# LSTM on one core: ScalarE issues the first loads, bank 0 is rescaled before Wh's low halves, two engines store the last step

### What is the reference?

```python
xW = jnp.einsum('ntd,dg->ntg', x, Wx) + b            # x (32, 128, 512), Wx (512, 2048)
def step(carry, xw_t):
    prev_h, prev_c = carry
    a = xw_t + prev_h @ Wh                           # Wh (512, 2048)
    i = sigmoid(a[:, :H]); f = sigmoid(a[:, H:2*H])
    o = sigmoid(a[:, 2*H:3*H]); g = tanh(a[:, 3*H:])
    next_c = f * prev_c + i * g
    next_h = o * tanh(next_c)
    return (next_h, next_c), next_h
out = x + swapaxes(scan(step, (h0, 0), swapaxes(xW, 0, 1)), 0, 1)
```

### What does the change do?

ScalarE issues the loads of x's first chunk and of h0, ahead of all else that it does; SyncE starts with Wx's blocks, and the second chunk of x goes out after the third block. `fix(0)` moves from behind to ahead of the low halves of Wh's blocks 0 to 2. In the last chunk the store is split into three steps and one, where it was two and two, and of the last step's four DMAs SyncE issues two and ScalarE the other two.

```diff
-                parts = 2 if known(i) and chunk_of(i, k) == NCH - 1 else 1
-                for r in range(parts):
-                    a, b = CH * r // parts, CH * (r + 1) // parts
+                ends = known(i) and chunk_of(i, k) == NCH - 1
+                for a, b in ((0, CH - 1), (CH - 1, CH)) if ends else ((0, CH),):
                     sp.wait_ge(out_ready, CH * chunk_of(i, k) + b)
-                    for j in range(J):
+                    for j in range(J // 2 if ends and b == CH else J):
                         sp.dma_start(out_units[chunk_of(i, k), j, :, a:b, :],
                                      out_buf[Q * j:Q * j + Q, k % 2, a:b, :]).then_inc(out_stored[k % 2], 16)
...
-            load_x(0, 0)
             for m in range(M):
                 sp.dma_start(wx_raw[:, m, :], wx_rows[m, :, :]).then_inc(wx_in[m], 16)
-                if m == 0:
-                    for j in range(J):
-                        sp.dma_start(h0_in[Q * j:Q * j + Q, :], h0_rows[j, :, :]).then_inc(h0_loaded, 16)
-                if m == 1:
+                if m == 2:
                     load_x(0, 1)
...
+            for j in range(J):
+                act.dma_start(x_raw[Q * j:Q * j + Q, 0, :, :], x_units[0, j, :, :, :])\
+                   .then_inc(x_raw_loaded[0], 16)
+            for j in range(J):
+                act.dma_start(h0_in[Q * j:Q * j + Q, :], h0_rows[j, :, :]).then_inc(h0_loaded, 16)
             act.sem_inc(seeded, PB)
...
+            act.wait_ge(out_ready, T)
+            for j in range(J // 2, J):
+                act.dma_start(out_units[NCH - 1, j, :, CH - 1:CH, :],
+                              out_buf[Q * j:Q * j + Q, (NCH - 1) % 2, CH - 1:CH, :])\
+                   .then_inc(out_stored[(NCH - 1) % 2], 16)
...
+            fix(0)
             for m in range(3):
                 weight_lo(wh_raw, wh_part, wh_scale, m, wh_hi_ready, wh_lo_ready)
-            fix(0)
```

### Where does the old version spend its time?

One profiled execution on the slowest core, in us unless ns is written; L12 is line 12 of the kernel. 1 busy time (PEld: TensorE's weight loads), 2 busy tenths in 40 slices (PEclk: granted clock), 3 DMA queues, 4 the chain that ended last, 5 costly groups with the idle time before them and its releaser, 6 DMA issues.

```text
span 718.3 us, 30612 instructions
## 1 busy us (share of the span) xinstructions
PE 680.6 (95%) x12453; PEld 326.2 (45%) x12453; DVE 514.3 (72%) x1901; ACT 324.1 (45%) x859; POOL 13.3 (2%) x42
## 2 busy tenths in 40 slices
PE   1659999999999999999999999999999999999996
PEld 0224444444444444444444444444444444444442
DVE  5978777677777777776767777777777776777664
ACT  3854354444444443544444444444443544444442
POOL 1000000000000000000000000000000000000000
PEclk9979999999999999999999999999999999999999
DMA  8800111110111111001111110111111111111100
GB/s 305 269 1 18 44 44 44 44 32 26 30 44 44 44 44 40 24 25 42 44 44 44 44 29 26 33 44 44 44 44 34 27 26 44 44 29 30 29 16 16
DMA packets 57295, 34.09 MB, mean 47 GB/s; under 512 B 6464, under 2 KB 56256, under 8 KB 56256
## 3 DMA queue, kind: packets, MB, share of 16 engines
q1 hardware_dynamic: 57280, 33.91, 16.8%
HBM read 25.49 MB, written 8.39 MB: 47 GB/s over the span
## 4 chain that ended last, share of the span: by engine, by line
PE 93%; ACT 2%; DVE 2%; DMA 1%; SPq 1%; issue 0%; POOL 0%; ACTq 0%; DVEq 0%
PE gates L639 47%; PE gates L632 45%; DMA wx_raw<-in_L_cond_Wx_dram 1%; PE gates L673 1%; ACT wx_part L301 1%; DVE wh_part L409 1%; ACT wh_part L296 1%; SPq L209 0%; SPq L238 0%; SPq L235 0%; DVE wx_max L404 0%; DVE gates L473 0%; DVE x_max L417 0%; DVE bias_first L401 0%; ACT if_act L339 0%
## 5 line engine op out<-in xcount | busy, mean ns | idle before, releaser
L632 PE MATMUL gates<-wx_part,x_part 128*32 128x512 f16 x6144 | 356.2, 381 | 19.7 <-ACT wx_part L301 19.1
L639 PE MATMUL gates<-wh_part,hT 128*32 128x512 f16 x6144 | 355.5, 380 | 10.7 <-DVE gates L473 10.7
L632 PEld LDWEIGHTS gates<-wx_part,x_part 128*32 128x32 f16 x6144 | 165.0, 97 | 189.7 <-issue 22.9
L639 PEld LDWEIGHTS gates<-wh_part,hT 128*32 128x32 f16 x6144 | 155.9, 97 | 188.7 <-DVE hT L504 37.9
L339 ACT ACTIVATE if_act<-gates,unscale 128x256 f32<-128x256 f32 x128 | 60.7, 474 | 340.0 <-PE gates L639 340.0
L484 DVE TENSOR_TENSOR fc<-if_act,c 128x128 f32<-128x128 f32 x128 | 37.4, 292 | 132.2 <-ACT if_act L339 132.2
L500 DVE SCALAR_TENSOR_TENSOR h_part<-tc,h_scale,o_act 128x64 f16<-128x64 f32 x254 | 67.1, 264 | 32.2 <-ACT tc L348 32.2
L328 ACT ACTIVATE gates<-bias_units,seed_scale 128x512 f32<-128x512 f32 x124 | 83.2, 671 | 0.0
L348 ACT ACTIVATE tc<-c 128x64 f32<-128x64 f32 x256 | 59.9, 309 | 30.8 <-DVE c L490 30.8
L504 DVE STREAM_TRANSPOSE hT<-h_part 128x64 f16<-128x64 f16 x254 | 62.3, 245 | 8.7
L343 ACT ACTIVATE o_act<-gates,unscale 128x128 f32<-128x128 f32 x128 | 63.0, 492 | 0.0
(11 more groups left out here) (67 smaller groups left out, 142.1 us busy)
## 6 DMA issues: line engine op xcount, KB each, us to landing
x_raw<-in_x_dram SPq DMA_DIRECT2D x128, 64.0 KB, 2.0
x_res<-in_x_dram SPq DMA_DIRECT2D x128, 64.0 KB, 1.9
out_dram<-out_buf SPq DMA_DIRECT2D x124, 64.0 KB, 1.6
wx_raw<-in_L_cond_Wx_dram SPq DMA_DIRECT2D x4, 1024.0 KB, 7.4
wh_raw<-in_L_cond_Wh_dram SPq DMA_DIRECT2D x4, 1024.0 KB, 14.4
bias_units<-in_L_cond_b_dram SPq DMA_DIRECT2D x4, 64.0 KB, 15.0
out_dram<-out_buf SPq DMA_DIRECT2D x8, 32.0 KB, 1.6
h_in<-in_cond_dram SPq DMA_DIRECT2D x4, 16.0 KB, 4.2
```

What stands on the lines that cost most here:

```text
L632: last = nc.tensor.matmul(gates[Q * j:Q * j + Q, s % PB, :], x_part[:, a, s % CH, m, :], unit_block(wx_part, b, m, j), start=False, stop=F ...
L639: last = nc.tensor.matmul(gates[Q * j:Q * j + Q, s % PB, :], hT[:, s % 2, a, m, :], unit_block(wh_part, b, m, j), start=False, stop=stop, ...
```

### How fast was the old version?

| | before |
|---|---|
| median of 3 runs (lowest, highest) | 721.06 us (719.53, 721.78) |
| the profiled execution: time, span | 720.11 us, 718.3 us |
| PE busy | 680.6 us, 95% of the span |
| VectorE busy | 514.3 us, 72% |
| ScalarE busy | 324.1 us, 45% |
| mean granted TensorE clock | 0.992 |
| PE busy in 0 to 18, 18 to 36, 36 to 45 us | 2.32, 10.82, 0.16 us |
| DMA share in the same stretches | 0.86, 0.87, 0.00 |

### Faster or slower?

Run time stayed within half a per cent, down by 0.19%.

Over 20 runs each the changed kernel took 719.00 us (718.56 to 719.41) and the kernel before 720.23 us (718.95 to 721.78); the ratio is 0.9981, with a 95% interval of 0.9974 to 0.9988. It is faster, by 1.2 us where 5.1 had been forecast; at 0.2% this lies within the 0.3% to which the prediction gave a chance of 0.08. The profiled span fell from 718.3 to 717.0 us.

What follows compares the result with a forecast made beforehand. PE was taken to bound the untouched loop; the change acts on the start's serial chain and the last store. Gains of 3.7 + 0.5 + 0.9 = 5.1 us gave 715.9 us, range 713.2 to 718.3.

Steps and rivals of the forecast that it cites:

- The moved rescaling: Start: with bank 0 rescaled before the low halves, the first sigmoid starts at about 49.5 instead of 53.24; 3.7 us.
- The last store: End: four store issues of about 0.44 us each, now two on each engine in parallel, save 0.9 us.
- The loads: Start: earlier loads end VectorE's waits for h0 and Wx's last block; gain 0.5 us, between loss 2 and gain 2.
- The half of the step on Wx: Start: Wx's last block should land about 2 us sooner, as Wx is no longer issued behind x and h0.
- The strongest way to the slower side: Start: x and h0, starved by Wx, land at about 16; VectorE's chain starts 7 us late; 723.5 us; slower 0.03.

### Why was the prediction right and wrong?

The measured gain was 1.2 us (720.23 to 719.00, ratio 0.9981, interval 0.9974 to 0.9988), where 5.1 us had been forecast (721.06 us less 5.1 is 715.96; the prediction wrote 715.9) and a time of at most 718.3. The main cause of so small a gain is that x's first chunk, loaded in a second queue beside three 1 MB blocks of Wx, was read at 12.5 us instead of 4.4. By this Wx's scale came 3.60 us later in the profile, and the two other parts of the change had gained 4.7 (3.92 and 0.77). With the loads moved alone the kernel took 724.06 us against 720.46 before, 3.6 us more; with the loads put back and the rest kept it took 714.53 us, 4.5 us less than with the whole change. The two prices of the loads are not the same, and the two other parts gained 5.9 us by the last run where the profile of the whole change has 4.7; the interval of this 5.9 is 4.5 to 7.9 us, and so the difference is not clear of noise.

- The moved rescaling, forecast at 3.7 us: right in size and in path. PE was to follow VectorE block by block, and the high half that ScalarE makes of the next chunk of x, ahead of the first sigmoid, was to keep part of the gain. PE's wait fell from 10.67 to 3.78 us, its last matmuls of the first step started at 51.11 us, ScalarE's half of x at 52.51 and the sigmoid behind it at 52.92. The prediction took the start of this half as given; what sets it is VectorE, which finishes the half's scale 0.09 us earlier, at 52.42. Counted from Wx's scale, the sigmoid came 3.92 us sooner; with the loads put back it came as soon after the scale (29.10 us for 29.09).
- The last store, forecast at 0.9 us: right. The stretch from the last result to the end fell from 3.37 to 2.60 us, by 0.77; it was not run alone.
- The loads, forecast at a gain of 0.5 us between a loss of 2 and a gain of 2: this term failed, in sign and size; it cost 3.60 us in the profile, and the 4.1 us between the two account for the gap of 3.9 us between forecast and gain. The half of the step on Wx was right: ScalarE read the second of its four blocks at 9.09 us instead of 11.97. What was mis-sized was the sharing. The prediction had seen that x and h0 now share the transfer engines with three blocks of Wx, but treated it as a doubt of about 2 us either way. From 6 to 10 us the transfer engines moved as many packets of one queue as of the other, 190 each, so the queue with rows of 512 bytes got 6% of the bytes beside rows of 8 KB; from 3 to 4 us they moved none of it, for a reason that stays open.
- The strongest way to the slower side, x and h0 starved by Wx, was the one that happened, in part, and the prediction left slower times a chance of 0.03. It was priced at a landing near 16 us and a chain 7 us late; x was read at 12.5, soon after three of the four blocks were through (3.12 MB by 11 us), and the chain came 3.6 us late. h0 was read 5.48 us later (14.09 for 8.61), but VectorE's waits inside the chain, for Wx's last block (0.71 us) and for ScalarE's first x half (0.86 us), were gone: from h0 to Wx's scale it took 9.74 us instead of 11.62, and these two waits are 1.57 of the 1.88 us. So the other parts covered it and the kernel was still faster.

Two other readings of the late x fell. It was not ScalarE's queue: with Wx held back until x had landed, ScalarE's loads were read at 4.38 us and the kernel took 715.45 us. It was not a precedence of SyncE's queue either: with x on SyncE's queue and Wx on ScalarE's, 192 packets of each queue moved in 6 to 10 us, x was read at 12.92 us and the kernel took 719.11 us. The Trainium skill (DMA: Bandwidth & Descriptors, section Issuing engines are not separate DMA queues) says that loads issued by several engines run on the same 16 transfer engines and interleave, so that a second issuer saves issue time alone. The runs agree: Wx's first three issues began 1.8 us sooner or more, and x paid 8.1 us for it.

### What carries over to other kernels?

A small load that heads the chain belongs ahead of the large ones in the same queue, or the large ones must wait until it has landed; a second queue beside them did not make it sooner here, and with short rows against long ones its share, while both were at work, went by rows and not by bytes. Before moving an issue, ask what will be in flight beside it, and count the packets of both queues in that stretch of the trace.
When a change has several parts, read each one from a landmark to the next (here Wx's scale, the first sigmoid, the last result, the end): the total of 1.3 us in the span hid parts of +3.6, -3.9 and -0.8.

### What did the runs show of the hardware?

- Two DMA queues on the same transfer engines moved the same number of packets from 6 to 10 us: 190 and 190, and with the queues swapped 192 and 192, while the bytes stood at 1.43 and 0.09 MB. It was not so throughout: from 3 to 4 us the queue with the short rows moved none beside 49, and with the queues swapped 36 beside 45.
- A load of 256 KB in rows of 512 bytes, which ahead of the large loads was read 3.65 us after its first issue (0.73 to 4.38), was read after 11.77 us beside them (0.73 to 12.50).
- The times of single runs spread less where the rescaling comes early: over 0.85 us in 20 runs of the changed kernel, and over 0.63 (4 runs, loads put back), 0.27 (4, Wx held back) and 0.51 (10, queues swapped). Where it comes late they spread over 2.83 us in 20 runs and 3.61 in 15 of the kernel before, and 1.67 in 6 with the loads moved alone. VectorE's wait for Wx's last block does not go with this: with the loads put back it is there (0.91 us), with the loads moved alone it isn't. The mean granted TensorE clock was 0.993 to 0.996 in the runs with the early rescaling and 0.988 to 0.992 in the 21 runs with the late one that have it on record. What makes the spread is not shown.
